# Dense probabilities, layer norm ended in PSUM, mask by TensorE, root by GpSimd, and a new order of the parts of a step

**Profiler page.** The page is one execution under the profiler, slowest core; times in us unless marked ns, Lnnn a source line. Parts: engine busy times, 40 slices in busy tenths (PEclk is TensorE's granted clock), DMA queues, the critical chain, the costliest instruction groups (busy, mean ns, idle before and its releaser), DMA issues. The chain is left out here.

```text
span 1078.0 us, 31522 instructions; the slowest of 8 cores (1073.2 to 1078.0 us)
## 1 busy us (share of the span) xinstructions
PE 890.5 (83%) x11947; PEld 659.4 (61%) x11947; DVE 868.6 (81%) x1568; ACT 745.2 (69%) x1865; POOL 635.2 (59%) x544
## 2 busy tenths in 40 slices
PE   6868888988888988988779776788788888888875
PEld 2347776776767767767644222466666666666664
DVE  3588999999999999999524996588888888887853
ACT  3237887887887887878726542467777777777773
POOL 0557677577577576676410772567666675765530
PEclk9798999998998999999989999799999999999997
DMA  5523332432433333333210000324343333423220
GB/s 159 152 60 70 90 81 65 119 88 70 111 89 87 95 92 101 82 86 101 75 59 1 1 0 0 82 72 115 80 112 85 95 96 78 119 48 85 63 52 8
DMA packets 62492, 84.19 MB, mean 78 GB/s; under 512 B 14724, under 2 KB 33672, under 8 KB 62216
## 3 DMA queue, kind: packets, MB, share of 16 engines
q1 hardware_dynamic: 62344, 82.19, 29.7%
HBM read 37.90 MB, written 0.20 MB: 35 GB/s over the span
## 5 line engine op out<-in xcount | busy, mean ns | idle before, releaser
L1015 POOL TENSOR_TENSOR qk_rows<-rot_products 128x512 f32<-128x512 f32 x168 | 214.8, 1279 | 104.5 <-DVE rot_products L831 103.6
L831 DVE TENSOR_TENSOR rot_products<-psum,rot_scaled 128x1024 f32<-128x1024 f32 x168 | 203.4, 1211 | 13.8 <-ACT squares L679 9.9
L1023 POOL TENSOR_TENSOR qk_rows<-qk_rows,rnorm 128x512 f32<-128x512 f32 x168 | 182.7, 1116 | 52.4 <-DVE rnorm L865 52.4
L449 PE MATMUL psum<-wqkv_hi,xs_hi 128*128 128x512 f32 x252 | 120.1, 477 | 30.4 <-DVE rot_products L831 25.2
L679 ACT ACTIVATE squares<-psum 128x512 f32<-128x512 f32 x168 | 98.1, 594 | 52.8 <-PE psum L453 51.7
L838 DVE TENSOR_REDUCE sumsq<-squares 128x8 f32<-128x512 f32 x168 | 113.5, 676 | 0.0
L482 PE MATMUL psum<-ident,qk_rows 128*128 128x128 f32 x672 | 102.4, 285 | 9.3 <-POOL qk_rows L1023 9.0
L712 ACT ACTIVATE probs<-psum,minus_row_max 128x64 f32<-128x64 f32 x336 | 100.5, 327 | 6.5 <-DVE minus_row_max L871 5.0
L1004 POOL TENSOR_TENSOR probs<-probs,rden 128x512 f32<-128x512 f32 x84 | 89.0, 1068 | 24.7 <-DVE rden L890 24.7
L574 PE MATMUL psum<-mlp_normed,w 128*128 128x128 f32 (+1 forms) x252 | 43.0, 314 | 73.0 <-DVE mlp_normed L914 73.0
L453 PE MATMUL psum<-wqkv_hi,xs_lo 128*128 128x512 f32 x252 | 102.5, 407 | 0.4 <-POOL xs_lo L997 0.3
(11 more groups left out here) (161 smaller groups left out, 2047.7 us busy)
## 6 DMA issues: line engine op xcount, KB each, us to landing
v_pairs<-v_rows SPq DMA_DIRECT2D x672, 64.0 KB, 2.0
wqkv_staged<-in_Wqkv SPq DMA_DIRECT2D x36, 512.0 KB, 4.6
wo<-in_Wo SPq DMA_DIRECT2D x12, 512.0 KB, 6.7
w<-in_W SPq DMA_DIRECT2D x12, 341.0 KB, 7.0
qk_scale<-in_qk_scale SPq DMA_DIRECT2D x12, 128.0 KB, 3.9
w<-in_W SPq DMA_DIRECT2D x12, 128.0 KB
mb_bc_pick<-in_mb_bc_pick SPq DMA_DIRECT2D x1, 1024.0 KB, 6.1
gla_v_w<-in_gla_v_w SPq DMA_DIRECT2D x1, 512.0 KB, 6.6
```

Of the source, the lines that this page charges most:

```text
L449: PE.matmul(bank_c, xh, hi, start=True, stop=False)
L831: V.tensor_tensor(m["mm"][:, c % 2, :, :].rearrange("p a (h e) -> p a h e", e=DH), ps, cos_sin, ALU.mult)\
L1015: G.tensor_tensor(m["qk"][:, s % 2, c * CH:(c + 1) * CH].rearrange(half, a=2, e=DH // 2), cos, sin[:, :, ::-1, :], ALU.add).then_inc(S["ad ...
L1023: G.tensor_tensor(part, part, m["rn"][:, s % 2, HC * c:HC * c + HC].unsqueeze(2).to_broadcast([P, HC, DH]), ALU.mult).then_inc(S["rot_done ...
```

**Timings so far.**

| | before |
|---|---|
| time, median of 3 runs | 1077.77 us (1076.97 to 1078.13) |
| time of the profiled execution (its span) | 1078.0 us; all cores 1073.2 to 1078.0 us |
| PE busy | 890.5 us, 83% |
| PE weight loads busy | 659.4 us, 61% |
| DVE busy | 868.6 us, 81% |
| ACT busy | 745.2 us, 69% |
| POOL busy | 635.2 us, 59% |
| mean granted clock, by core | 0.942 to 0.959 |

**Computes.**

```python
    def _L0_ffn_ref(x, Wqkv, q_scale, k_scale, Wo, ln_g, ln_b, W1, b1, W2, b2):
        DIM = 128
        DEPTH = 6
        HEADS = 16
        DIM_HEAD = 64
        WINDOW = 32
        INNER = HEADS * DIM_HEAD
        DIM_INNER = int(DIM * 4 * 2 / 3)
        QK_SCALE = 8.0

        def shift_tokens(t):
            a, s = jnp.split(t, 2, -1)
            s = jnp.pad(s, ((0, 0), (1, 0), (0, 0)))[:, :-1]
            return jnp.concatenate([a, s], -1)

        def l2norm(t):
            return t / jnp.maximum(jnp.linalg.norm(t, axis=-1, keepdims=True), 1e-12)

        ...
        def local_attention(q, k, v):
            b, h, n, d = q.shape
            w = WINDOW
            nw = n // w
            bq = q.reshape(b, h, nw, w, d)
            bk = k.reshape(b, h, nw, w, d)
            bv = v.reshape(b, h, nw, w, d)

            def look(t):
                p = jnp.pad(t, ((0, 0), (0, 0), (1, 0), (0, 0), (0, 0)))
                return jnp.concatenate([p[:, :, :nw], p[:, :, 1:]], axis=3)
            bk2, bv2 = (look(bk), look(bv))
            seq = jnp.arange(n).reshape(nw, w)
            seq_p = jnp.pad(seq, ((1, 0), (0, 0)), constant_values=-1)
            jt = jnp.concatenate([seq_p[:nw], seq_p[1:]], axis=1)
            it = seq[:, :, None]
            jb = jt[:, None, :]
            mask = (it < jb) | (it > jb + w) | (jb == -1)
            sim = jnp.einsum('bhwie,bhwje->bhwij', bq, bk2) * QK_SCALE
            sim = jnp.where(mask, -jnp.finfo(sim.dtype).max, sim)
            attn = jax.nn.softmax(sim, -1)
            out = jnp.einsum('bhwij,bhwje->bhwie', attn, bv2)
            return out.reshape(b, h, n, d)

        def attn_layer(x, Wqkv, qs, ksc, Wo):
            b, n, _ = x.shape
            qkv = x @ Wqkv
            q, k, v = jnp.split(qkv, 3, -1)
            sh = lambda t: t.reshape(b, n, HEADS, DIM_HEAD).transpose(0, 2, 1, 3)
            q, k, v = (sh(q), sh(k), sh(v))
            q = l2norm(q) * qs
            k = l2norm(k) * ksc
            freqs, scale = rotary_tables(n)
            cos, sin = (jnp.cos(freqs), jnp.sin(freqs))
            q = q * cos * scale + rotate_half(q) * sin * scale
            inv = 1.0 / scale
            k = k * cos * inv + rotate_half(k) * sin * inv
            out = local_attention(q, k, v)
            out = out.transpose(0, 2, 1, 3).reshape(b, n, INNER)
            return out @ Wo

        def ffn_layer(x, g, bln, W1, b1, W2, b2):
            mu = x.mean(-1, keepdims=True)
            var = ((x - mu) ** 2).mean(-1, keepdims=True)
            xn = (x - mu) / jnp.sqrt(var + 1e-05) * g + bln
            hg = xn @ W1 + b1
            a, gate = jnp.split(hg, 2, -1)
            return a * jax.nn.gelu(gate, approximate=False) @ W2 + b2
        for i in range(DEPTH):
            x = attn_layer(shift_tokens(x), Wqkv[i], q_scale[i], k_scale[i], Wo[i]) + x
            x = ffn_layer(shift_tokens(x), ln_g[i], ln_b[i], W1[i], b1[i], W2[i], b2[i]) + x
        return x
...
    x = L0_attn_a_hidden_state
    ...
    x = x + _L0_ffn_ref(_layernorm(x, axis=-1), L0_ffn_Wqkv, L0_ffn_q_scale, L0_ffn_k_scale, L0_ffn_Wo, L0_ffn_ln_g, L0_ffn_ln_b, L0_ffn_W1, L0_ffn_b1, L0_ffn_W2, L0_ffn_b2)
    ...
    x = x + _L0_ffn_ref(_layernorm(x, axis=-1), L0_ffn_Wqkv, L0_ffn_q_scale, L0_ffn_k_scale, L0_ffn_Wo, L0_ffn_ln_g, L0_ffn_ln_b, L0_ffn_W1, L0_ffn_b1, L0_ffn_W2, L0_ffn_b2)
    return x
```

**Patch.**

1. Probabilities are held without zero blocks. Before, each transposed probability block was laid out with a zero block beside it, so that one product of 128 rows by 64 columns gave both heads of a pair; its copy out of PSUM was split in two halves of 64 rows, one on ScalarE and one on VectorE. Now one ScalarE copy of 128 rows takes both, and the product with v is made by 64-row matmuls of 32 columns, one for each head, twice as many. The output projection's operand and the order of the rows of Wo follow.
2. The centred rows of the layer norm stay in PSUM; ScalarE's copy of them goes, and VectorE's two operations of the norm read PSUM, the first also writes it.
3. The mask is put into the score banks by two bfloat16 matmuls, not by a ScalarE copy.
4. The reciprocal root of the norms of q and k: nine VectorE operations (a Newton iteration) become one VectorE maximum and one GpSimd power.
5. The order of the parts of a step is new in all four queues of both stacks; the second stack's three-matmul fillers (`pe_between`, two a step) are gone. ScalarE's and GpSimd's new orders are left out below.

```diff
-        masks = sb("masks", [P, 2, 2 * WIN])
+        masks = sb("masks", [P, 2, 2 * WIN], BF16)
+        ident_b = sb("ident_bf16", [P, P], BF16)
+        minus_half = sb("minus_half", [P, 1])
...
-        ot = sb("o_t", [P, HP // 2, WPT, 2, WIN])
-        ln_xc = sb("mlp_centered", [P, P])
...
-        probs_t = sb("probs_t", [P, HP, WPT, 2, WIN])
+        probs_t = sb("probs_t", [P, HP, WPT, WIN])
...
-        def pe_between(s, bank_of):
-
-            pe_busy(3, bank_of(s, 0))
...
-        def probs_block(g, par):
-
-            rows = slice(64 * par, 64 * par + 64)
-            return (m["pt"][rows, 4 * g:4 * g + 4, :, par, :].rearrange("p h w i -> p (h w) i"),
-                    tr_ps[g][rows, :].rearrange("p (x i) -> p x i", i=WIN))
+        def probs_block(g):
+
+            return m["pt"][:, 4 * g:4 * g + 4, :, :].rearrange("p h w i -> p (h w i)"), tr_ps[g]
...
+        def pe_mask(s):
+
+            for par in range(2):
+                wait(PE, S["exp1_done" if par else "sub_done"], s)
+                PE.matmul(s_ps[par], ident_b[:, :], mask_of(s), start=True, stop=False, skip_group_check=True)
...
-                if s == STACKS[stack_of(s)][0]:
-                    for g in range(2):
-                        wait(PE, S["exp1_done" if g else "sub_done"], s)
-                        PE.matmul(s_ps[g], ident[:, :], mask_of(s), start=True, stop=False, skip_group_check=True)
-                else:
-                    PE.wait_ge(S["mask"], mask_fills(s))
...
-                PE.wait_ge(S["pT_odd"], 2 * s + 2)
                 if s > STACKS[stack_of(s)][0]:
                     PE.wait_ge(S["stream"], stream_after(s - 1))
             for w in range(WPT):
                 for j in range(2):
-                    hp, at = 2 * q + j, 2 * P * (q % 2) + 2 * WIN * w
-                    last = PE.matmul(o_ps[q // 2][DH * j:DH * j + DH, at:at + 2 * WIN],
-                                     m["vp"][:, s % VP_SLOTS, w, DH * hp:DH * hp + DH],
-                                     m["pt"][:, hp, w, :, :].rearrange("p a i -> p (a i)"), start=True, stop=True)
-            if q % 2:
-                last.then_inc(S["o_mm"], 1)
+                    hp, at = 2 * q + j, P * q + WIN * w
+                    for par in range(2):
+                        rows = slice(64 * par, 64 * par + 64)
+                        last = PE.matmul(o_ps[par][DH * j:DH * j + DH, at:at + WIN],
+                                         m["vp"][rows, s % VP_SLOTS, w, DH * hp:DH * hp + DH],
+                                         m["pt"][rows, hp, w, :], start=True, stop=True)
+                        if (q, w, j) == (HP // 2 - 1, WPT - 1, 1):
+                            last.then_inc(S["o_mm"], 1)
...
-        def act_mask(s):
-
-            if s == STACKS[stack_of(s)][0]:
-                return
-            A.wait_ge(S["exp1_done"], s)
-            A.wait_ge(S["sub_done"], s)
-            A.activation(psum[:, 4:6, :].rearrange("p g (h k) -> p g h k", k=2 * WIN), mask_of(s, 2), ACT.Copy)\
-                .then_inc(S["mask"], 1)
...
-            A.activation(*probs_block(g, 0), ACT.Copy).then_inc(S["pT_ev"], 1)
+            A.activation(*probs_block(g), ACT.Copy).then_inc(S["pT_ev"], 1)
...
             A.wait_ge(S["center_mm"], s + 1)
             A.activation(ln_sq[:, :], center_ps, ACT.Square).then_inc(S["xc_ev"], 1)
-            A.activation(ln_xc[:, :], center_ps, ACT.Copy).then_inc(S["xc_ev"], 1)
...
-        def dve_rnorm(s):
-
-            ss, hs, y, t_ = m["ss"][:, :], m["hs"][:, :], m["ny"][:, :], m["nt"][:, :]
-            at = RSQ_OPS * s
+        def dve_floor(s):
+
             V.wait_ge(S["red_done"], QKC * s + QKC)
-            V.tensor_scalar(hs, ss, 1e-24, -RSQ_C, ALU.max, ALU.mult).then_inc(S["rsq"], 1)
-            V.wait_ge(S["rsq"], at + 1)
-            V.tensor_scalar(y.bitcast(I32), hs.bitcast(I32), -0.5, float(MAGIC - 2 ** 30), ALU.mult, ALU.add)\
-                .then_inc(S["rsq"], 1)
-            V.wait_ge(S["rsq"], at + 2)
-            V.tensor_tensor(t_, y, y, ALU.mult).then_inc(S["rsq"], 1)
...
-            V.wait_ge(S["rsq"], at + 8)
-            wait(V, S["rot_done"], QKC * (s - 1))
-            V.scalar_tensor_tensor(m["rn"][:, s % 2, :], t_, 3.0 * RSQ_K ** 2, y, ALU.add, ALU.mult).then_inc(S["rsq"], 1)
+            wait(V, S["rnorm"], s - 1)
+            V.tensor_scalar(m["hs"][:, s % 2, :], m["ss"][:, :], 1e-24, None, ALU.max).then_inc(S["ss_floor"], 1)
...
-        def dve_probs_t(s, g):
-
-            V.wait_ge(S["pT_mm"], 2 * s + g + 1)
-            wait(V, S["o_mm"], 2 * s)
-            V.tensor_copy(*probs_block(g, 1)).then_inc(S["pT_odd"], 1)
...
-            V.scalar_tensor_tensor(xn[:, :], ln_xc[:, :], vec[:, par, 0:1], ln_rstd[:, :], ALU.mult, ALU.mult)\
+            V.scalar_tensor_tensor(var_ps, center_ps, vec[:, par, 0:1], ln_rstd[:, :], ALU.mult, ALU.mult)\
                 .then_inc(S["xn1"], 1)
             V.wait_ge(S["xn1"], s + 1)
-            V.tensor_scalar(xn[:, :], xn[:, :], vec[:, par, 1:2], None, ALU.add).then_inc(S["xn2"], 1)
+            V.tensor_scalar(xn[:, :], var_ps, vec[:, par, 1:2], None, ALU.add).then_inc(S["xn2"], 1)
...
+        def pool_rnorm(s):
+
+            G.wait_ge(S["ss_floor"], s + 1)
+            wait(G, S["rot_done"], QKC * (s - 1))
+            G.tensor_tensor(m["rn"][:, s % 2, :], m["hs"][:, s % 2, :], minus_half[:, :].to_broadcast([P, 2 * HEADS]),
+                            ALU.pow).then_inc(S["rnorm"], 1)
...
         def pe_stack(k):
             (first, end), on = STACKS[k], steps_of(k)
             if k == 0:
-                for step in range(first - 2, end - -2):
-                    on(step + 1, pe_proj, 1)
-                    on(step - 2, pe_wo, 0)
-                    on(step, pe_qk_t, 0)
-                    on(step - 2, pe_wo, 1)
-                    on(step, pe_qk_t, 1)
+                for step in range(first - 2, end + 2):
                     on(step + 1, pe_proj, 2)
-                    on(step - 2, pe_center)
-                    on(step, pe_qk_t, 2)
                     on(step, pe_qk_t, 3)
                     on(step + 1, pe_proj, 3)
-                    on(step - 2, pe_var)
-                    on(step - 1, pe_probs_t, 0)
-                    on(step, pe_scores, 0)
                     on(step - 2, pe_gate)
                     on(step - 2, pe_up)
+                    on(step, pe_scores, 0)
                     on(step, pe_scores, 1)
+                    on(step - 1, pe_probs_t, 0)
+                    on(step + 1, pe_proj, 4)
                     on(step - 1, pe_probs_t, 1)
                     on(step - 2, pe_down)
-                    on(step + 1, pe_proj, 4)
                     on(step + 1, pe_proj, 5)
+                    on(step + 1, pe_qk_t, 0)
                     on(step - 1, pe_pv, 0)
                     on(step - 1, pe_pv, 1)
                     on(step - 1, pe_pv, 2)
                     on(step - 1, pe_pv, 3)
                     on(step + 2, pe_proj, 0)
+                    on(step + 1, pe_qk_t, 1)
+                    on(step - 1, pe_wo, 0)
+                    on(step - 1, pe_wo, 1)
+                    on(step + 2, pe_proj, 1)
+                    on(step + 1, pe_mask)
+                    on(step - 1, pe_center)
+                    on(step + 1, pe_qk_t, 2)
+                    on(step - 1, pe_var)
             else:
-                for step in range(first - 1, end - -2):
+                for step in range(first - 0, end + 3):
+                    on(step - 1, pe_qk_t, 0)
+                    on(step - 1, pe_qk_t, 1)
+                    on(step - 3, pe_gate)
+                    on(step - 3, pe_up)
+                    on(step - 1, pe_qk_t, 2)
+                    on(step - 1, pe_proj, 5)
+                    on(step - 3, pe_down)
+                    on(step - 1, pe_qk_t, 3)
+                    on(step - 2, pe_probs_t, 0)
+                    on(step, pe_proj, 0)
+                    on(step - 1, pe_scores, 0)
+                    on(step, pe_proj, 1)
                     on(step - 2, pe_probs_t, 1)
-                    on(step, pe_proj, 1)
-                    on(step - 1, pe_scores, 0)
+                    on(step - 1, pe_scores, 1)
                     on(step, pe_proj, 2)
-                    on(step - 1, pe_scores, 1)
                     on(step - 2, pe_pv, 0)
+                    on(step, pe_proj, 3)
                     on(step - 2, pe_pv, 1)
-                    on(step, pe_proj, 3)
                     on(step - 2, pe_pv, 2)
                     on(step - 2, pe_pv, 3)
                     on(step - 2, pe_wo, 0)
                     on(step - 2, pe_wo, 1)
                     on(step, pe_proj, 4)
                     on(step - 2, pe_center)
+                    on(step, pe_mask)
                     on(step - 2, pe_var)
-                    on(step, pe_between, qk_bank)
-                    on(step, pe_proj, 5)
-                    on(step - 2, pe_gate)
-                    on(step, pe_qk_t, 0)
```

(140 more changed lines are left out.)

100 lines of the change are left out of this document (27 added, 73 removed).

**Estimate beforehand.** VectorE bounds the first stack, then TensorE; a tile's three-step path bounds the second. Savings of 26 and 27 us, together 53, less about 2 for longer starts and ends, gave 1027 us, range 1000 to 1062 us.

**Effect.** Slower: a run takes 15.1% more time than it did.

The kernel after takes 1241.9 us (median of 4 runs, 1240.0 to 1243.6) against 1078.0 us of the kernel before in the same call: ratio 1.151, 95% interval 1.148 to 1.154. It is 164 us slower, where 1027 us was forecast. Its cores end at 1228.8 to 1238.2 us, with a mean granted clock of 0.857 to 0.871.

What follows compares the result with a forecast made beforehand.

Steps and rivals of the forecast that it cites:

- VectorE sets the pace of the first stack, and loses 4.4 us of work a step; TensorE becomes the limit: First stack: VectorE, busy 18.5 of 19.4 us a step, falls to 14 us; TensorE limits at about 17.4 us.
- the 18.3 us forecast: First stack's step after the change, TensorE's about 17.4 us plus remaining waits; 24 steps x 1.1 = 26 us saved.
- The forecast sum: Both stacks: 26 us saved in the first and 27 in the second, less about 2 for longer starts and ends.
- Should the power take 5 us, GpSimd becomes the limit near 19.5 to 20 us a step, and the kernel ends at about 1095 us: Strongest rival: slow GpSimd power before the four scalings, tile's path grows; about 1095 us; chance of slower 0.09 overall.
- A fall of TensorE's clock without the fillers would cost less than that case: Losing the second stack's fillers might lower TensorE's clock, costing less than the slow power's 1095 us; no own chance.
- In the second stack the path of a tile over three steps sets the pace, and 2 to 3 us taken from it give 1.5 us a step: Second stack: 2 to 3 us leave the path at root, mask and norm; step 21.4 to 19.9 us, 27 us saved.
- The product with v is no dearer: TensorE's product with v: twice the matmuls do half the columns each, so no added time was counted.
- Fuller queues wait less; the new orders bring nothing bad: Second stack: fuller queues wait less, counted within the 1.5 us a step saved; no separate size given.

**Why the prediction was wrong.**

**The main cause of the measured outcome is the GpSimd power.** It took 5.42 us for 32 values a row. With that one operation made a multiplication, which took 0.24 us in the same place and leaves the root out, the kernel fell from 1241.9 to 1120.0 us; with the root given back to VectorE's Newton iteration (nine short operations) to 1129.4 us. Put alone into the kernel before, the power made 1081.1 us into 1257.1 us.

**The second cause is the new order of the parts.** With Newton's root in both, the new orders took 1129.4 us and the old ones 1057.3 us, with the other three parts of the change (probabilities, norm, mask) in both: 72 us. All of it lies in the first stack (21.1 for 17.9 us a step); in the second stack both take 21.5 us, although the old orders there still have their fillers and the new ones don't. Of 164 us, then, the power has 112, the new orders 72 and the other three parts -24; the remaining 4 us are the difference of the kernel before between two calls (1078.0 and 1081.1 us) and rounding. The shares hold for this way of taking the change apart: in the old orders the power cost 176 us, in the new ones 112.

Point by point:

- *VectorE sets the pace of the first stack, and loses 4.4 us of work a step; TensorE becomes the limit.* Right as a mechanism. The copies of 1.35 us are gone, the norm fell from 1.05 and 0.96 us to 0.35 each, and with the probabilities, the norm and the mask changed but the old orders and Newton kept, so with some 2.6 us less work for VectorE, the step fell from 19.7 to 17.9 us with TensorE busy 320 of 350 us. That is even below the 18.3 us forecast, which had counted on the root and the orders as well.
- *The forecast sum has no term for the power on GpSimd.* This is the step that failed most. No row of the kernel before had a power, and the sum counted only what it frees on VectorE (1.8 us a step), at no cost to GpSimd or to the path of a tile. GpSimd's other operations take 1.0 to 1.3 us for 512 values a row; the power took 5.42 us for 32, which is 23 times a multiplication of the same operands (0.24 us), and 169 ns a value against 2.6 ns of an addition (1.31 us / 512). The Trainium skill, in the page GPSIMD Engine Reference, section 3.1, gives a measured 4497 ns for a `tensor_tensor` add of 2048 values; by that figure 512 values are an estimated 1.12 us, and the trace agrees (1.05 to 1.31 us). The figure is for adds, and the power is 65 times dearer a value here.
- *Should the power take 5 us, GpSimd becomes the limit near 19.5 to 20 us a step, and the kernel ends at about 1095 us.* The duration was right within half a microsecond and the time wrong by 147 us: a second step that failed. The cost was read from GpSimd's load (13.5 us a step and 5 more are 18.5, not 19.5), and the longer path of a tile got almost no price. The load wasn't the limit: GpSimd was busy 81% of the first stack after (178.8 of 220 us). The power stands in the one way from the norms to the transposes of q and k, with nothing in TensorE's queue to fill it, so TensorE waited 3.9 us a step (58.6 us in 15 steps) and up to 4.4, and then ran at half clock: 0.50 to 0.55 for 8 us of busy time, against 1.00 in the 4 us before the gap. In the kernel before with the power alone a step grew by 4.4 us in the first stack and 3.3 in the second, of an operation of 5.4 us that freed 1.9 us of VectorE.
- *A fall of TensorE's clock without the fillers would cost less than that case.* As it was meant, for the second stack, the trace speaks for it: with the new orders, Newton's root and no fillers, the clock stood at 0.99 to 1.00 on every core from 740 to 900 us, and the step was that of the old orders with fillers. What the forecast missed is the first stack, where the mean clock fell from 0.95 to 0.91 with the new orders alone and to 0.84 with the power too (the second stack's then fell as well, to 0.82 to 0.86). With fillers in its two gaps (new orders, Newton) the kernel was 12.4 us faster although they took 1.6 us a step. The Trainium skill, in the page TensorE: Matmul & The Clock Gate, part 1, tells of two states of that clock, 1.2 GHz idle and 2.4 GHz busy; the stretches of 0.50 and of 1.00 in the traces are those two levels.
- *In the second stack the path of a tile over three steps sets the pace, and 2 to 3 us taken from it give 1.5 us a step.* Failed: 21.2 us a step before, 21.5 with probabilities, norm and mask changed in the old orders, 21.5 with the new orders and Newton. For the old orders the trace shows where the gain went, by reading, not by a run. There a step of the second stack, counted from ScalarE's `xs_hi` copy, has its norm's two operations 1.25 us shorter, but reaches them later: ScalarE's last square of a step waits in the queue behind the first copy of the output, and that copy can't start before the whole product with v is done, as each of its two banks now gets a part from every quarter. Before, the first bank was complete after half. In about every second step TensorE also stops in the product, which has twice the instructions, for about 1 us with nothing in the profile to wait for:

```profile
784.78 0.94 PE L530 MATMUL psum<-probs_t,v_pairs 64*64 64x32 f32 x49
786.82 0.43 PE L530 MATMUL psum<-probs_t,v_pairs 64*64 64x32 f32 x15 [1.10 <-issue]
...
789.26 0.60 ACT L711 ACTIVATE o_t<-psum 128x512 f32<-128x512 f32 x1 [3.26 <-PE psum L530]
789.75 0.59 ACT L671 ACTIVATE squares<-psum 128x512 f32<-128x512 f32 x1
```

  The same two ScalarE parts in the kernel before, where `xs_hi` started at 763.45 us (at 779.03 us above):

```profile
770.41 0.60 ACT L728 ACTIVATE o_t<-psum 128x512 f32<-128x512 f32 x1
...
771.26 0.60 ACT L679 ACTIVATE squares<-psum 128x512 f32<-128x512 f32 x1 [0.25 <-PE psum L453]
```

  The square started 7.8 us after `xs_hi` before, and 10.7 us after it with the dense probabilities; over 700 to 1000 us the means are 7.8 and 10.4. What was gained in the norm is spent there: the norm ends 16.3 us after `xs_hi` before and some 16.4 us after it here. With the new orders and Newton the square is back at 7.0 us, and the norm still ends at 16.2 us; what holds it there stays open.
- *The product with v is no dearer.* Right at full clock: 2.08 us a step for the 64 matmuls before and 2.07 us for the 128 of the new kind. In the kernel after, behind a gap, it took 3.64 us, which is the clock and not the split. The stops of 1 us in the second stack, told above, were not in the sum.
- *Fuller queues wait less; the new orders bring nothing bad.* The new orders were credited with a share of the gain without a row behind it. They cost 3.2 us a step in the first stack. What was found of it: TensorE waits for the copy of the probabilities and for the last rotation (24.4 us of waits in 300 us, where its waits for other engines in the old orders are 9.0), and its clock falls there. An estimate from the windows of 150 to 500 us: TensorE is idle 2.8 us of a step and not 1.5, and busy 18.3 us for the same work and not 16.4, at a clock of 0.91 for 0.97. Fillers brought the clock back to 0.96 and yet the step only to 20.7 us. It is not one wait: with ScalarE's second copy of v moved forward, which takes the wait for the transfers of v away, the kernel got slower (1147.6 for 1129.4 us). It is not one queue either: with only TensorE's queue back in the old order the kernel took 1222.5 us, and with only ScalarE's new order put into the old set 1204.7 us, and both lose more than the 72 us to be explained. How the 72 us divide between the waits, and which placement begins them, stays open.

**What to carry to other kernels.**

An operation that no row of the kernel prices is the first thing to be costed, and a sum that leaves it out has to carry its rival with a real chance: here one instruction, 42 times, was 112 us. A long operation on a path without slack costs its latency, whatever share of its engine is free, and on top of that what TensorE loses in clock after the gap. In queues that interleave several steps, several waits can have nearly one length, so one that the profile names last is no proof that its removal pays; and in the two mixtures tried here one queue's order, exchanged alone, cost more than the whole set, so the orders could not be judged one by one.

**What the runs showed of the hardware.**

- The GpSimd power of two f32 operands took 5.42 us for 128 x 32 values in 32 of the 42 places of the kernel after, and up to 5.95 us in the others; a multiplication of the same operands took 0.24 us.
- VectorE's two operations of the norm took 1.05 and 0.96 us with their operands in SBUF, with GpSimd at work beside them, and 0.35 us each with them in PSUM. No run tells whether the place of the operands or the neighbour makes the difference.
- After a gap of 4.4 us TensorE's granted clock was at 0.50 to 0.55 for 8 us in which it was busy without a break. With fillers in the gaps of the first stack, six cores held a mean of 0.96 or 0.97 from 150 to 500 us, and two cores of one die, with the same program at the same time, 0.80 and 0.81.
- The product of 128 rows by 64 columns in 64 f32 matmuls took 2.08 us, and split into 128 matmuls of 64 rows by 32 columns 2.07 us, both at full clock.
